# Casting the expert weights in 96 copies of 64 rows in place of 48 copies of 128 rows, beside the attention of a transformer layer

## The diff under test

The same bytes are cast by 96 DMAs of 64 rows, and the wait of the mixture counts 96. The n-th copy is issued in the unit u where 2(u+1)/5, rounded down, first exceeds n: units 2, 4, 7, 9, 12, 14 and so on up to 239, alternately two and three units apart.

```diff
 def gpsimd_cast(e, c, s, u):
     E = c.E
-    if u < NU and u % 5 == 2 and u // 5 < 3 * NE:
-        i = u // 5
+    for n in range(min(96, 2 * u // 5), min(96, 2 * (u + 1) // 5)):
+        i = n // 2
         src, dst = (("gw", "WG"), ("uw", "WU"), ("dw", "WD"))[i // NE]
-        i = i % NE
+        r = 128 * (i % NE) + 64 * (n % 2)
         e.wait_ge(s["s_mm"], 8 * u + 1)
-        e.dma_start(out=E[dst][128 * i:128 * i + 128, :], in_=E[src][128 * i:128 * i + 128, :]).then_inc(s["wcast"], 16)
+        e.dma_start(out=E[dst][r:r + 64, :], in_=E[src][r:r + 64, :]).then_inc(s["wcast"], 16)
@@ gpsimd_ffn
-    e.wait_ge(s["wcast"], 16 * 48)
+    e.wait_ge(s["wcast"], 16 * 96)
```

## What the kernel has to compute

```python
Q, K, V = proj(Wq), proj(Wk), proj(Wv)                 # 8 heads, 2 x 128 wide
A1 = einsum('bhqd,bhkd->bhqk', Q1, K1) * scaling
A2 = einsum('bhqd,bhkd->bhqk', Q2, K2) * scaling
attn = softmax(A1) - lam * softmax(A2)
O = einsum('bhqk,bhkd->bhqd', attn, V)
O = rms_norm(O) * rms_scale * (1 - LAMBDA_INIT)
x = layernorm(x + O @ Wo.T)
shared = (silu(x @ sg) * (x @ su)) @ sd
routed = sum over the 2 chosen experts e of coeff_e * (silu(x @ gate_w[e]) * (x @ up_w[e])) @ down_w[e]
x = layernorm(x + routed + shared)
```

## Baseline

| what | value |
|---|---|
| time, median of 3 runs | 4278.57 us (4176.09 to 4367.57) |
| profiled execution, its own time | 4168.61 us |
| its span, slowest core (cores 4101.6 to 4166.9) | 4166.9 us |
| busy: TensorE, ScalarE, VectorE, GpSimd | 92%, 60%, 51%, 9% |
| chain that ended last, by engine | TensorE 73%, DMA 8%, ScalarE 7%, SyncE's queue 4% |
| DMA queue of the transposes and SyncE's copies | 378.70 MB, 54.2% of 16 engines' span |
| DMA queue of GpSimd, casts among it | 271.22 MB, 26.7% |
| a cast, from issue to landing, median (gate, up, down) | 12.7, 10.6, 9.6 us |

### Its profile

The page is one execution under the profiler, slowest core; times in us unless marked ns, Lnnn a source line. Parts: engine busy times, 40 slices in busy tenths (PEclk is TensorE's granted clock), DMA queues, the critical chain, the costliest instruction groups (busy, mean ns, idle before and its releaser), DMA issues.

```text
span 4166.9 us, 72627 instructions; the slowest of 8 cores (4101.6 to 4166.9 us)
## 1 busy us (share of the span) xinstructions
PE 3827.7 (92%) x24231; PEld 2321.0 (56%) x24231; DVE 2143.9 (51%) x4295; ACT 2490.3 (60%) x4716; POOL 360.9 (9%) x444
## 2 busy tenths in 40 slices
PE   8899899999999999899999979956885999999997
PEld 7566567676667666657667745523332444444443
DVE  2565466666666666556666656632441111111587
ACT  1877688887888888778888879911120233333221
POOL 0000000000000000000000000000006011111321
PEclk9998899999999999999999999978997999999998
DMA  9887898999989999989898899899975988888664
GB/s 194 144 162 138 129 169 158 173 166 163 166 163 166 180 164 159 146 161 159 168 168 159 161 167 159 159 107 176 237 179 211 252 254 252 254 253 237 209 194 146
DMA packets 1407307, 745.79 MB, mean 179 GB/s; under 512 B 1324498, under 2 KB 1324660, under 8 KB 1392628
## 3 DMA queue, kind: packets, MB, share of 16 engines
q1 hardware_dynamic: 1327892, 378.70, 54.2%
q0 software_dynamic: 46560, 271.22, 26.7%
q10 hardware_dynamic: 32496, 91.24, 7.0%
HBM read 378.30 MB, written 170.92 MB: 132 GB/s over the span
## 4 chain that ended last, share of the span: by engine, by line
PE 73%; DMA 8%; ACT 7%; SPq 4%; issue 3%; DVE 3%; POOL 2%; ACTq 0%; DVEq 0%; POOLq 0%
PE PS L374 18%; PE PS L385 17%; PE PS L256 10%; ACT AB L435 7%; PE PS L760 7%; PE PS L749 7%; DMA AB<-AB 6%; PE PS L259 5%; PE PS L783 5%; SPq L704 3%; PE PS L798 2%; PE PS L609 2%; POOL XS L1134 1%; DMA AB<-XS 1%; DMA AB<-XN 1%
## 5 line engine op out<-in xcount | busy, mean ns | idle before, releaser
L435 ACT ACTIVATE AB<-PS 128x1024 bf16<-128x1024 f32 x2048 | 2076.1, 1023 | 443.0 <-PE PS L374 304.3
L385 PE MATMUL PS<-AB 128*128 128x256 bf16 x8192 | 1242.1, 275 | 74.5 <-DMA AB<-AB 71.7
L374 PE MATMUL PS<-AB 128*128 128x512 bf16 x4096 | 1231.1, 382 | 43.7 <-ACT AB L435 24.8
L385 PEld LDWEIGHTS PS<-AB 128*128 128x128 bf16 x8192 | 805.1, 98 | 619.1 <-issue 119.3
L465 DVE TENSOR_TENSOR AB<-AB 128x2048 bf16<-128x2048 bf16 x512 | 602.1, 1217 | 5.6
L490 DVE CAST AB<-PS 128x256 bf16<-128x256 f32 x672 | 283.1, 421 | 510.9 <-PE PS L256 354.6
L256 PE MATMUL PS<-AB 128*128 128x256 bf16 x4096 | 532.2, 276 | 0.5 <-DVE AB L241 0.5
L374 PEld LDWEIGHTS PS<-AB 128*128 128x128 bf16 x4096 | 354.4, 98 | 252.5 <-issue 217.3
L899 DVE TENSOR_TENSOR AB<-AB,PS 128x512 bf16<-128x512 bf16 x188 | 128.1, 687 | 663.0 <-PE PS L760 658.2
L840 ACT ACTIVATE AB<-PS 128x512 bf16<-128x512 f32 x188 | 112.4, 598 | 594.5 <-PE PS L749 576.0
L256 PEld LDWEIGHTS PS<-AB 128*128 128x128 bf16 x4096 | 405.2, 99 | 51.4 <-issue 0.6
(11 more groups left out here) (128 smaller groups left out, 1774.3 us busy)
## 6 DMA issues: line engine op xcount, KB each, us to landing
AB<-XS ACTq DMA_DIRECT2D x112, 512.0 KB, 4.5
YS<-AB ACTq DMA_DIRECT2D x31, 1024.0 KB, 13.3
WG<-gw POOLq DMA_DIRECT2D x16, 1024.0 KB, 12.7
XS<-AB POOLq DMA_DIRECT2D x64, 256.0 KB, 4.0
WU<-uw POOLq DMA_DIRECT2D x16, 1024.0 KB, 10.6
WD<-dw POOLq DMA_DIRECT2D x16, 1024.0 KB, 9.6
AB<-XN POOLq DMA_DIRECT2D x32, 512.0 KB, 11.3
X1F<-AB SPq DMA_DIRECT2D x32, 512.0 KB, 7.1
```

The source lines that it names most:

```text
L374: mm = e.matmul(c.SP[br][:, 512 * b:512 * b + 512], ab(bQ[h % 2] + 4096 * br + 128 * qt, 128), ab(bK[h % 2] + 4096 * br + k0 + 512 * b, 51 ...
L385: mm = e.matmul(c.OV[v % 2], ab(bPT[v % 3] + 128 * kt, 128), ab(bV[(v // 32) % 2] + 256 * kt, 256), start=(kt == 0), stop=(kt == 31))
L435: e.activation(ab(dst + 1024 * j, 1024), c.SP[br], AF.Exp, scale=SCALE, accum_out=af(fD[u % 2] + 4 * br + j, 1)).then_inc(s["exps"], 1)
```

## Measured

New time over old: 0.9884, so faster.

| | before | after |
|---|---|---|
| time, median of 17 runs | 4216.93 us (from 4172.72) | 4161.38 us (from 4105.72) |
| ratio, 95% interval | | 0.9884 [0.9841, 0.9928] |
| attention ends (last product with V starts), mean of 8 cores | 2708.3 us | 2661.3 us |
| the same, earliest and latest core | 2677.9, 2735.8 us | 2653.8, 2671.8 us |
| TensorE's waits for the transposes in the attention, mean of 8 cores | 59.4 us | 26.3 us |

A forecast was written before the change was run, and what follows sets the result against it. TensorE was taken to bound the attention, the DMA engines close behind. Excess of 53 + 18 + some 15 us, about 85, half won: 4169 less 42 gives about 4127, stated as 4135 us; 8 in 10 between 4080 and 4250.

The forecast's parts named there:

- The place: Attention: a cast of a whole expert matrix, with company, delays the transposes; TensorE waited 71.7 us in 9 waits.
- The strongest rival: Attention: stalls come of the meeting, not the size; 72 us of waits double, about 4240 us; no separate chance given.
- two terms that cancelled: Attention: about 85 us of excess could be won, and about half of it was taken as won.
- 42 us: Attention: the forecast gain, about half of the excess, taken from the profiled 4169 us to give about 4127 us.
- 85 us: Attention: all that can be won, 53 + 18 us and some 15 us at the last weight load.
- half of it: Attention: share taken as won, since halves meet stores twice as often and collisions leave part of the wait.
- 53 us over: Attention, first 80 units from first to 17th cast: 857.5 us where 10.05 us each would make 804.
- 18 us over: Attention, five units after the 32nd cast: 67.9 us in place of 50, with TensorE's clock at 0.85.
- the 15 us for the stall at the load of the output weights: Last weight load: some 15 us of excess, estimated from the other two and counted as winnable.
- The extra issues: GpSimd: 48 more issues at 0.51 us each, 25 us on a mostly waiting engine, nothing on the path.

## Looking back

### Why the prediction was right, and which of its terms was off

The main cause of the measured 0.9884 is that the transposes were held up less behind each issue of GpSimd: on the mean of the eight cores TensorE's waits for the transposes fell from 59.4 to 26.3 us, and the attention ended 47.0 us sooner. One wait, at the load of the output weights, stayed (20.4 us before, 21.1 after); all the others together fell from 39 to 5 us.

**The place was right.** The prediction put the loss in the attention, in TensorE's waits for transposes that a cast of an expert matrix with company had held up, and forecast 4127 to 4135 us from 4169, that is 0.990 to 0.992. The traces of all eight cores, cast by cast, bear the place out. A stall is counted here where the chain of waits has a stretch of over 6 us on a transpose that begins within 14 us behind the cast:

| casts followed by a stall | no other transfer of GpSimd within 9 us | another within 9 us |
|---|---|---|
| before: 128 rows | 4 of 176 | 70 of 208 |
| after: 64 rows, spread | 0 of 360 | 17 of 408 |
| pairs of 64 rows, back to back | 5 of 176 | 59 of 208 |
| 128 rows, moved away from other transfers | 3 of 312 | 0 of 72 |
| 256 rows | 100 of 116 | 63 of 76 |

In the rows of before and after, 8 of the 70 and 8 of the 17 stand at the load of the output weights; the 72 of the fourth row have their company 6.8 to 8.9 us away. With the whole casts moved away the waits fell to 16.7 us on the mean core, at 0.9876 of the time before, [0.9795, 0.9958]; with casts twice as large and half as many they rose to 164.5 us, and the lowest time was 1.036 of that before. So there are two ways to hold the transposes up for too long, one large copy or several near each other, and for a cast by itself the edge lies between 128 and 256 rows. Halves issued back to back, the same load at the same moment, took 0.9956 [0.9902, 1.001] and left the waits at 49 to 70 us on cores 4 to 7: it is the load within a short time that matters, and not the size of one DMA. That the edge is set by the three buffers between the transposes and the products with V is argued from the kernel; their number was not changed in any run. The Trainium skill says in DMA: Bandwidth & Descriptors, section "Issuing engines are not separate DMA queues", that transfers of GpSimd, ScalarE and SyncE all run on the same 16 engines and interleave. The traces agree: copies on GpSimd's queue delay transposes that SyncE's queue issues, with waits of up to 20.4 us on the slowest core of before. The loads that ScalarE issues meanwhile do not decide: of the casts of before with company, 40 of 120 stalled with such a load from 5 us ahead to 9 us behind, and 30 of 88 without; of the casts of 256 rows without company, 36 of 44 with such a load and 64 of 72 without.

**The strongest rival was wrong.** It said that the meeting may count and not the size, so that twice as many meetings would double the waits. Meetings did become more: of 96 half casts on core 0, 40 have another transfer of GpSimd within 1.25 us, where 22 of 48 did on core 5 before. But core 0 is left with one wait, and casts twice as large and half as many nearly tripled the waits.

**The sum was off in two terms that cancelled,** and that 42 us were forecast and 47.0 came is luck to that extent. The prediction held 85 us to be winnable and took half of it, because halves would still collide. Both were off. The collisions of halves cost little: on the mean core the first 80 units from the first cast on lost 36.7 us before, against the 804 us of an even pace, and 2.2 us after. But less was to be won. The prediction had read 53 us over in these units from the slowest core, core 5, where the eight cores give 22 to 54 us. It had read 18 us over in the five units after the 32nd cast, against 50 us; these units take 45.9 us where nothing stalls (cores 1 and 7 before, seven cores after, within 0.2 us), so core 5 lost 22 us there, but the mean core 9 us, of which 7 were won. On core 5 itself, in the one profiled execution of each kernel, the attention ended 69.3 us sooner, not half of the 85:

```profile
core 5 of [0, 1, 2, 3, 4, 5, 6, 7], span 4166.9 us
L385 PE MATMUL PS<-AB x8192: 269/273/421, 134.1 to 2735.8; 128*128 128x256 bf16 x200
...
core 5 of [0, 1, 2, 3, 4, 5, 6, 7], span 4207.1 us
L385 PE MATMUL PS<-AB x8192: 269/272/421, 133.4 to 2666.5; 128*128 128x256 bf16 x200
```

On core 5 a part of the 53 us was TensorE's clock, as the windows of cores 5 and 0 of the kernel before show (us, busy times of TensorE, its weight loads, VectorE, ScalarE and GpSimd, granted clock, DMA share, GB/s):

```profile
core 5: us, PE busy (x) PEld busy (x) DVE busy (x) ACT busy (x) POOL busy (x), PEclk, DMA share, GB/s
300.00:480.00 180.00, 172.92 (x1072) 114.88 (x1072) 103.31 (x217) 130.21 (x248) 6.15 (x9) 0.82 0.84 141
...
core 0: us, PE busy (x) PEld busy (x) DVE busy (x) ACT busy (x) POOL busy (x), PEclk, DMA share, GB/s
300.00:480.00 180.00, 164.94 (x1156) 111.73 (x1157) 106.88 (x227) 139.59 (x273) 6.25 (x9) 0.95 0.91 160
```

In these 180 us the records hold 1072 matmuls on core 5 and 1156 on core 0: at 180/1156 us each, 84 matmuls are 13 us that core 5 lost against core 0 while it was busier. And the 15 us for the stall at the load of the output weights were not won: its wait is 20.4 us on the mean core before and 21.1 after, and still 14.6 us with the whole casts moved away, the last of them 127 us ahead of that load.

**The extra issues cost nothing,** as forecast: GpSimd is busy for 391.7 us in place of 360.9, and it has 0% of the chain of waits. Two halves did take longer to land than a whole: the up weights 6.8 us for a half, 13.6 for two, where a whole took 10.6. The share of the DMA engines that GpSimd's queue holds did not grow, 26.7% of the span both times. The Trainium skill advises in DMA: Bandwidth & Descriptors, section "Bandwidth", to batch DMAs to 1 MiB and more, for 75% of the peak or better, from a table of loads from HBM into SBUF. The landing times here, of copies from HBM to HBM, point the same way, and yet the time fell, since the copies themselves are on nobody's path.

**A us of wait cost more than a us.** After the change 33.1 us less of waits brought 47.0 us on the mean core, and the doubled casts' 105.1 us more cost 150.4 us: 1.4 us each time. The rest is TensorE running the same matmuls more slowly. Six cores (0, 1, 3, 5, 6, 7) have the same number of matmul records before and after, about 17640 from 120 us to the end of the attention. On their mean TensorE's idle time in this stretch fell from 102.3 to 70.0 us, 32.3 us, and its busy time for the same matmuls from 2484.2 to 2473.1 us, 11 us. With the doubled casts, on the four cores with these records (1, 3, 5, 7), the idle time rose by 94 us and the busy time by 48 us. The granted clock falls to 0.50 (1.2 GHz) in a long wait, as the section on the hardware shows, and a matmul with V takes up to 421 ns beside a median of 273.

Open: on core 5, 26 of the 48 casts of before had no other transfer of GpSimd within 1.25 us, and one of these stalled, with company 6 us behind; 22 had company, and 8 stalled. What spared the other 14 was not tried. How the limit moves with the number of buffers was not tried either.

### What to carry to other kernels

A background copy that shares the DMA engines with transfers on the critical path should be sized together with what else is issued within the same ten us or so, and then spread; moving whole copies away from their neighbours gave as much here as halving them. To size it against the time that the buffers of the critical transfers cover is the natural measure, but no run here varied the buffers. When an excess is to be priced, read it on every core and take out stretches at a lower granted clock, and look which of the stalls the change touches at all.

### What the runs showed of the hardware

In a stall the DMA engines were not merely sharing their rate: they moved less. The windows of core 5 of the kernel before, ahead of and in the stall behind the 32nd cast (columns as above):

```profile
1741.00:1756.00 15.00, 14.89 (x110) 10.28 (x109) 11.43 (x22) 12.94 (x27) 2.19 (x3) 1.00 1.34 162
1756.00:1781.00 25.00, 4.70 (x27) 2.89 (x26) 2.35 (x6) 3.66 (x8) 0.00 (x0) 0.61 1.11 82
```

The zero fill issued at 1748.86 us and ScalarE's load of that time, by the view of the DMA issues from 1740 to 1790 us, and the queue of the transposes (packets, MB, share of 16 engines) from 984 to 1688 us and in the stall:

```profile
XS<-zf POOLq DMA_DIRECT2D x1, 26.4
AB<-XS ACTq DMA_DIRECT2D x1, 512.0 KB, 23.7
...
q1 hardware_dynamic: 292245, 73.68, 65.8%
...
q1 hardware_dynamic: 3193, 0.80, 71.5%
```

The engines count as busy (1.11) while they move 82 GB/s, half of the rate just ahead. The fill, whose median landing is 8.2 us, takes 26.4, and the load, with a median of 4.5 us, 23.7. The queue of the transposes shows it best: in the stall it moves 0.80 MB in 25 us, 32 GB/s, at a share of 71.5%, where in the even stretch it moved 105 GB/s at 65.8%. So the DMA share is not a measure of work done; why the transfers took longer was not tried. The granted clock is 0.61 over this stretch, and 0.50 (1.2 GHz) from 1766 to 1776 us, where TensorE stood still.

Cores 4 and 5 of the kernel before also show a clock of 0.81 and 0.82, between the two levels of 0.50 (1.2 GHz) and 1.00 (2.4 GHz), over the 180 us from 300 to 480 us, with TensorE busy for 171.54 and 172.92 us of them. On core 5 it was 1.00 in the 5 us ahead of 300 us, where a wait of 3.2 us began the stretch, and 1.00 again from 500 us, behind the next stall. What sets such a stretch off is open.
